# A new timetable for the work of the token tiles inside a one-core spectral vision kernel

## The chip, the cores and the metric

One core of a Trainium2 chip runs the whole kernel. The metric is the device time of one execution in microseconds (us). Group, stage and slot are the kernel's own units and are explained below; TensorE is PE in the profile, VectorE is DVE, ScalarE is ACT, GpSimd is POOL and SyncE is SP.

## The reference

Two things are computed, one behind the other, all in float32.

The first is a tower over 64 images of 64x64 pixels with 3 channels: a linear layer to 32 channels with a layer norm, then four layers, each a spectral convolution (a 2-D Fourier transform, a complex 32x32 mixing matrix for each of 24x12 kept modes, the transform back) plus a 1x1 convolution, a layer norm and (but for the last) a GELU, and at the end three small dense layers that leave one number per pixel:

```
h = layer_norm(x @ fc0_w + fc0_b, ln0_g, ln0_b)
for i in range(LAYERS):
    x1 = spectral_conv(h, w1, w2)
    x2 = einsum('bchw,oc->bohw', h, conv_w[i]) + conv_b[i]
    h = layer_norm(x1 + x2, ln_g[i], ln_b[i])
    if i < LAYERS - 1: h = gelu(h)
h = gelu(gelu(h @ fc1_w + fc1_b) @ fc2_w + fc2_b) @ fc3_w + fc3_b
```

The second works on the rows of the resulting images, which are tokens of length 64: a masked linear attention with a layer norm, and then a product-key memory. Per token and head (8 heads) two searches for the 16 best of 64 keys are combined, the 16 best of the combinations are chosen, 16 rows are gathered from a table of keys and values and added with softmax weights, and a causal softmax attention over the sums, a projection and a layer norm follow.

```
q = (x @ Wq_pk) ...; sim = einsum('pbnhd,pkhd->pbnhk', q, pk_keys)
scores, idx = top_k(sim, 16)          # for both halves
final_scores, pk_idx = top_k(scores[0][:, None] + scores[1][None, :], 16)
k = einsum('bnhk,bnhkd->bnhd', softmax(final_scores), keys_table[ind])
v = einsum('bnhk,bnhkd->bnhd', softmax(final_scores), values_table[ind])
```

## The kernel before, in words

**The tower.** The 64 images go in 8 groups of 8. A group passes through five stages, one for the first linear layer and one for each of the four layers' results. A stage begins with 25 "step slots" (16 steps and 9 more in which the pipeline drains): `y_step` (L275, or L283 and L284, PE), squares and copies (L494 and L497, ACT), sums of squares (L623, DVE), reciprocal roots (`rsqrt_batch`, DVE), scaling (L654, DVE), transposes (L296, PE), norm and GELU (L504, ACT), transposes and copies (L662, DVE) and the transform along one axis (L312, PE; L515, ACT). Then come the mode phases, in which PE transforms along the other axis (`f3`, L407), mixes the modes (`mix`, L425), and goes back (`ts` L437, `hi` L447, `t3` L459); ACT clears the even results from PSUM and DVE the odd ones (`mix`: L716, four copies for each of six chunks). These have 13 slots. The fifth stage has no modes; it has 26 slots with the three dense layers (`fc1_step` to `fc3_step`; the last result is cleared by DVE at L675). So a group has 4 x 38 + 26 = 178 slots.

**The token tiles.** The 4096 rows make 32 tiles of 128, four to a group. While the tower works on group g, the tiles of group g-1 are in work too: at the end of each slot `slot()` issues the pieces of the tiles that the timetable has put there, on every engine in the same order. After the eighth group `tail` issues what is left. In the names below a tile is given by its offset, -4 to -1 for the tiles of the last group, -5 and less for older ones; `fold7/-5` is the piece `fold7` of tile -5.

The pieces of a tile, in order:

- `PRE`: a load of its rows (`hin`, SP), eight small matrix jobs (`hT` to `sim1`) for which one PSUM bank is shared, each job waiting until the one before it has been cleared, the layer norm `ln1`, the searches `A`, `B` and `C` with five pieces each (`max0`, `find0`, `drop0`, `max1`, `find1`; L1249, L1251, L1253; DVE) with `best` and `index` between them, and the selection of indices in three parts of three pieces each (`pick0eq` to `pick2sum`; L1327, L1330, L1332; DVE). The last one writes the indices (L1335) for which POOL waits. `expw` and `norm` make the weights.
- the sums: POOL gathers 16 rows for each of 8 heads (L1094, 16 indirect DMAs a head) into two buffers, so it can be two heads ahead at most; ACT scales them in four parts (`scale00` to `scale73`, L1204), DVE adds them (`fold`, L1348; `sum`, L1354 and L1358). After `sum` the buffer is free.
- `POST`: the attention over the sums (`h1Tq` to `res2`, with the exponentials `expa`, L1213, ACT), `ln2` and the store.

**The timetable.** `tile_events` gives each piece a time in units of one stage-and-a-bit (four units make a group): the pieces of `PRE` at equal distances from 0.04 to 0.88, the sums from 0.97 to 1.97, `POST` at times of its own, all shifted by one unit from a tile to the next. Since a group has five stages and four tiles, the units fall differently on the stages for each tile. `timetable` turns times into slots by two tables of slot ends: `TIME` for the sums (how long each slot takes) and `ROOM` for all else (how much each slot is to take in; with the value 0.2 for a slot with `rsqrt_batch`, 1.0 for other steps, 2.0 for the drain, 3.5 for a slot of `mix`). Matrix jobs get a slot of their own; other pieces at most three to a slot.

## Time and profile before

| | |
|---|---|
| median of 3 runs | 6725.14 us (6715.39 to 6726.67) |
| the profiled execution's own time | 6705.22 us |
| its span | 6703.4 us, mean granted clock of PE 0.782 |
| busy: PE, PEld | 4853.9 us (72%), 3797.2 us (57%) |
| busy: DVE | 4538.7 us (68%) |
| busy: ACT | 4032.3 us (60%) |
| busy: POOL (gathers, L1094, 4096 of them) | 4097.4 us (61%) |

The span has three parts: group 0 without token work (to 566 us), seven groups with it (some 760 us each, to 5862 us, where L675 clears the last pair of rows), and the tail to 6703.4 us. The groups from the second to the seventh of these have the same order of work and all look alike in the trace; the prediction takes the one from 2057.5 to 2819.4 us, and stages 1 to 4 and the last stage are counted in it. "Alone" is said of group 0, where a stage of the tower has no token work beside it.

### The profile page before, as it was taken

How to read it: one execution, taken by the hardware profiler on the slowest of the kernel's cores; microseconds unless marked ns; L12 is line 12 of the kernel's file. 1: busy time of each engine (PE TensorE's matmuls, PEld its weight loads, DVE VectorE, ACT ScalarE, POOL GpSimd, SP SyncE). 2: the span in 40 equal slices, each digit the busy share in tenths (PEclk: the TensorE clock that was granted, in tenths of full speed). 3: DMA queues.
4: the chain of work that ended last, by engine and by line, in shares of the span. 5: the costliest groups of instructions: out<-in, count | busy, mean ns of one | idle time of the engine just before them, and what ended most of it. 6: DMA issues, size and time to landing. Idle time of an engine off the chain costs nothing.

```text
span 6703.4 us, 135996 instructions
## 1 busy us (share of the span) xinstructions
PE 4853.9 (72%) x44522; PEld 3797.2 (57%) x44522; DVE 4538.7 (68%) x14790; ACT 4032.3 (60%) x9688; POOL 4097.4 (61%) x4100
## 2 busy tenths in 40 slices
PE   8888787887777787788878787788778877711111
PEld 7865666476645676376655676377655766311111
DVE  5555777687767767688767867688776777744441
ACT  5555566766666666766667666766657666733322
POOL 0000576676666776576766776577766766577775
PEclk9898788888887788878888888878788877955555
DMA  1000122122212222122212222122212222112211
GB/s 41 23 15 19 51 64 60 51 63 60 59 53 63 62 63 60 51 61 60 64 51 56 69 62 60 44 68 62 62 52 53 70 61 59 40 53 52 52 52 42
DMA packets 182079, 362.72 MB, mean 54 GB/s; under 512 B 88000, under 2 KB 90048, under 8 KB 181184
## 3 DMA queue, kind: packets, MB, share of 16 engines
q0 software_dynamic: 131072, 268.70, 15.3%
q1 hardware_dynamic: 50256, 84.79, 4.1%
q8 instruction: 376, 6.16, 0.4%
q14 instruction: 375, 3.07, 0.2%
HBM read 351.10 MB, written 2.10 MB: 53 GB/s over the span
## 4 chain that ended last, share of the span: by engine, by line
PE 32%; DVE 27%; issue 14%; POOL 14%; ACT 9%; SPq 1%; DMA 1%; DVEq 1%; ACTq 0%; POOLq 0%
POOL ffn L1094 14%; PE psum L437 4%; PE psum L447 3%; DVE ffn L1251 3%; PE psum L312 3%; PE psum L407 3%; DVE dk L716 2%; PE psum L283 2%; ACT ffn L1204 2%; PE psum L296 2%; DVE pl L662 2%; PE psum L275 2%; DVE ffn L1249 2%; PE psum L284 2%; PE psum L425 2%
## 5 line engine op out<-in xcount | busy, mean ns | idle before, releaser
L1094 POOL DMA_INDIRECT ffn<-in_kv,ffn x4096 | 4097.2, 1000 | 2569.9 <-issue 1941.3
L1204 ACT ACTIVATE ffn<-ffn 128x128 f32<-128x128 f32 x4096 | 1299.6, 393 | 689.1 <-DMA ffn<-in_kv,ffn 686.4
L623 DVE TENSOR_REDUCE ssq<-sq 128x16 f32<-128x512 f32 x640 | 437.1, 683 | 439.2 <-ACT yz L497 411.9
L494 ACT ACTIVATE sq<-psum 128x512 f32<-128x512 f32 x640 | 379.9, 594 | 480.7 <-PE psum L284 270.1
L283 PEld LDWEIGHTS psum<-wconv,h 128*128 128x128 f32 x4096 | 551.5, 207 | 153.2 <-issue 88.7
L283 PE MATMUL psum<-wconv,h 128*128 128x128 f32 x4096 | 606.4, 295 | 29.3 <-ACT yz L497 28.1
L296 PEld LDWEIGHTS psum<-cst,yz 128*128 128x128 f32 x2560 | 311.7, 151 | 518.0 <-DVE yz L654 252.6
L1348 DVE TENSOR_TENSOR ffn<-ffn 128x1024 f32<-128x1024 f32 x256 | 313.0, 1223 | 420.6 <-ACT ffn L1204 406.5
L296 PE MATMUL psum<-cst,yz 128*128 128x128 f32 x2560 | 438.7, 298 | 214.3 <-DVE yz L654 154.4
L425 PE MATMUL psum<-xg,wm 32*64 32x32 f32 x18432 | 485.5, 273 | 135.4 <-DVE dk L716 62.8
L312 PE MATMUL psum<-cst,pl 128*128 128x96 f32 x4096 | 560.5, 284 | 14.3 <-DVE pl L662 14.3
L425 PEld LDWEIGHTS psum<-xg,wm 32*64 32x64 f32 x18432 | 466.6, 200 | 161.5 <-issue 158.5
L284 PE MATMUL psum<-xg,cst 96*128 96x512 f32 x1024 | 550.2, 620 | 0.0
L312 PEld LDWEIGHTS psum<-cst,pl 128*128 128x128 f32 x4096 | 529.9, 203 | 19.0 <-issue 12.4
L572 ACT ACTIVATE dk<-psum 32x192 f32<-32x192 f32 x768 | 372.0, 484 | 172.6 <-PE psum L425 157.5
L716 DVE COPY dk<-psum 32x192 f32<-32x192 f32 x768 | 366.6, 477 | 142.2 <-PE psum L425 114.7
L654 DVE TENSOR_TENSOR yz<-yz,rs 128x512 f32<-128x512 f32 x640 | 437.4, 683 | 2.2
L662 DVE COPY pl<-psum 128x512 f32<-128x512 f32 x512 | 349.4, 685 | 123.5 <-PE psum L312 120.5
L504 ACT ACTIVATE h<-psum,lnc 128x512 f32<-128x512 f32 x512 | 398.2, 778 | 43.5 <-PE psum L296 40.4
L497 ACT ACTIVATE yz<-psum 128x512 f32<-128x512 f32 x640 | 379.3, 593 | 0.0
L437 PE MATMUL psum<-cst,dk 128*96 128x64 f32 x1536 | 253.7, 368 | 160.8 <-DVE dk L716 100.5
L1186 ACT ACTIVATE ffn<-psum 128x512 f32<-128x512 f32 (+1 forms) x352 | 167.3, 475 | 335.8 <-DVE ffn L1282 147.6
(145 smaller groups left out, 8905.8 us busy)
## 6 DMA issues: line engine op xcount, KB each, us to landing
wm<-in_modes SPq DMA_DIRECT2D x192, 384.0 KB
ffn<-in_kv,ffn POOLq DMA_INDIRECT x4096
tower<-pl SPq DMA_DIRECT2D x512, 2.0 KB
h<-in_x SPq DMA_DIRECT2D x64, 48.0 KB
ffn<-in_consts SPq DMA_DIRECT2D x1, 1497.0 KB, 7.8
ffn<-tower SPq DMA_DIRECT2D x32, 32.0 KB
out<-ffn SPq DMA_DIRECT2D x32, 32.0 KB
cst<-in_consts SPq DMA_DIRECT2D x1, 818.0 KB, 4.4
```

The costliest lines, as they stand in the source:

```text
L283: mm(y[:, j * P:(j + 1) * P], blk, w, start=(j == 0), stop=False, skip_group_check=True)
L284: last = mm(y, fwi[0:96, (r % 2) * P:(r % 2 + 1) * P], gi[0:96, at:at + BANK], start=False, stop=True, skip_group_check=True)
L296: last = nc.tensor.transpose(t_bank[:, j * P:(j + 1) * P], z[:, j * P:(j + 1) * P], ident)
L312: last = mm(a_bank[at % 2][:, j * 96:(j + 1) * 96], p[:, j * P:(j + 1) * P], fw, start=True, stop=True)
L425: last.append(mm(out, wm[rows, w0:w0 + 64], xs[rows, x0:x0 + 32], start=True, stop=True))
L437: last = mm(out[0:96, m * 64:(m + 1) * 64], m2[:, at:at + 96], cbd2, start=True, stop=True)
L623: V.tensor_reduce(ssq[:, b * 64 + (i % 4) * 16:b * 64 + (i % 4 + 1) * 16], sq[:, (i % 2) * BANK:(i % 2 + 1) * BANK].rearrange("p (a c) -> ...
L654: V.tensor_tensor(z, z, r, ALU.mult).then_inc(s_z, 1)
L662: V.tensor_copy(pl[:, (i % 2) * BANK:(i % 2 + 1) * BANK], b_bank[i % 2]).then_inc(s_bD, 1)
L716: last = V.tensor_copy(mix_dst(m2, n, part), mix_src(src, part))
L1094: self.nc.gpsimd.indirect_dma_start(out=self.gb[:, at:at + 128], out_offset=None, in_=self.d["kv"], in_offset=bass.IndirectOffsetOnAxis(ap ...
L1204: last = A(row, row, ACT.Identity, scale=self.wt[:, n * TOPK + k:n * TOPK + k + 1])
```

## The change

`tile_events` gives tile j of a group (j = 0 to 3) a step back of 0.104 j units for `PRE` and `POST`, and of half that for the sums, so that the `PRE` of the four tiles fall at nearly the same place of stages 1 to 4, and none in the last stage. The pieces of `PRE` are no longer at equal distances but at distances in proportion to a length that `pace` gives them. The sums take 0.94 units for 8 heads, not 1. `expw` and `norm` follow `sub` at a fixed distance. `ROOM` gives less to the steps (0.6, drain 1.3, `rsqrt` 0.1, last stage 0.6, 0.7, 1.2) and more to `mix` (4.0) and `ts` (0.7). No instruction is added or removed, but for table loads of ACT, which are placed by the order of the functions.

```diff
+TOP_PACE = {"max0": 2.0, "find0": 2.5, "drop0": 2.5, "max1": 2.0, "find1": 2.8}
+PACE = {"ln1": 3.5, "best": 3.0, "index": 4.5, "sub": 0.8}
+
+
+def pace(kind):
+
+    if kind[0] in "ABC":
+        return TOP_PACE[kind[1:]]
+    return 2.2 if kind[0:4] == "pick" else PACE.get(kind, 1.2)
...
-    start, end = 0.04, 0.88
+    back = 0.104 * (tile % TILES)
+    start, end = 0.08 - back, 0.92 - back
     events = [(start - 0.03, "hin")]
-    events += [(start + (end - start) * n / len(PRE), kind) for n, kind in enumerate(PRE)]
-    events += [(0.69, "expw"), (0.73, "norm")]
+    at, step = start, (end - start) / sum(pace(kind) for kind in PRE)
+    for kind in PRE:
+        events.append((at, kind))
+        at += step * pace(kind)
+        if kind == "sub":
+            events += [(at + 0.04, "expw"), (at + 0.08, "norm")]
     for u in range(HEADS):
         for p in range(PARTS):
-            events.append((0.97 + (u + (p + 1) / PARTS) / HEADS, "scale%d%d" % (u, p)))
-        events += [(0.99 + (u + 1) / HEADS, "fold%d" % u), (1.0 + (u + 1) / HEADS, "sum%d" % u)]
-    events += [(at, kind) for kind, at in POST]
+            events.append((0.98 - back / 2 + 0.94 * (u + (p + 1) / PARTS) / HEADS, "scale%d%d" % (u, p)))
+        events += [(1.0 - back / 2 + 0.94 * (u + 1) / HEADS, "fold%d" % u), (1.01 - back / 2 + 0.94 * (u + 1) / HEADS, "sum%d" % u)]
+    events += [(at - back, kind) for kind, at in POST]
...
-ROOM = slot_ends(1.0, 2.0, 0.2, {"f3": 0.7, "mix": 3.5, "ts": 0.5, "hi": 0.7, "t3": 0.7}, (1.0, 1.5, 2.0))
+ROOM = slot_ends(0.6, 1.3, 0.1, {"f3": 0.7, "mix": 4.0, "ts": 0.7, "hi": 0.7, "t3": 0.7}, (0.6, 0.7, 1.2))
```

What the tables give, for the order that groups 2 to 7 share. Stages 1 to 4 are the four with modes. The searches stood (A, B and C of a tile one after the other) from step 18 of stage 1 to its mode mixing, from step 23 of stage 2 to the end of its mixing, in steps 0 to 6 of stage 4, and in slots 4 to 12 of the last stage; the selections behind them ran into the steps of stage 2, through half the steps of stage 3, and lay in steps 10 to 20 of stage 4 and in slots 14 to 21 of the last stage. Now search A of each tile stands in steps 20 to 23 of its stage (22 and 23 in stage 4), and B, C and the selection in the modes of that stage, with the last piece or two in the first slot of the next. Matrix jobs in the steps of stages 1 to 4 and in the last stage: 13, 15, 11, 12 and 15 before, and now 11, 16, 13, 17 and 9. `hin/-4` stood in slot 0 of stage 1 and stands in slot 5.

(The line numbers of the token pieces are 16 higher in the changed kernel: L1094 is L1110, L1249 is L1265, L1348 is L1364.)

First place: DVE between two chunks of the mixing in stage 4 (L716 clears the odd half of a chunk; L707 is its bookkeeping). Before:

```order
L716 COPY dk<-psum 32x24x8 x4
L707 REGISTER_ALU
L716 COPY dk<-psum 32x24x8 x4
L707 REGISTER_ALU
L716 COPY dk<-psum 32x24x8 x4
L707 REGISTER_ALU
L716 COPY dk<-psum 32x24x8 x4
L1347 ISA
L1348 TENSOR_TENSOR ffn<-ffn 128x1024
```

and now:

```order
L716 COPY dk<-psum 32x24x8 x4
L1363 REGISTER_ALU
L1364 TENSOR_TENSOR ffn<-ffn 128x1024
L1376 REGISTER_ALU
L1379 TENSOR_TENSOR ffn<-psum,ffn 128x512
L1382 TENSOR_REDUCE ffn<-ffn 128x4
L1269 MATCH_REPLACE ffn<-ffn 128x50 x8
L1238 REGISTER_ALU
L1265 MAX ffn<-ffn 128x8 x8
L1238 REGISTER_ALU
L707 REGISTER_ALU
L716 COPY dk<-psum 32x24x8 x4
```

Four chunks followed each other with nothing between; now a fold, the scores' mask and maximum (`s0`) and two pieces of search C stand between two of them, and there is as much between the others.

Second place: DVE at the start of stage 4's steps (L623 is the sum of squares of a step). Before:

```order
L623 TENSOR_REDUCE ssq<-sq 128x16
L1277 REGISTER_ALU
L1249 MAX ffn<-ffn 128x8 x8
L1222 REGISTER_ALU
L1251 MAX_INDEX ffn<-ffn 128x8 x8
L1222 REGISTER_ALU
L1347 REGISTER_ALU
L1348 TENSOR_TENSOR ffn<-ffn 128x1024
L1353 REGISTER_ALU
L1354 TENSOR_TENSOR ffn<-ffn 128x512
```

and now:

```order
L623 TENSOR_REDUCE ssq<-sq 128x16
L1348 TENSOR_REDUCE ffn<-ffn 128x4x8
L1238 REGISTER_ALU
L1351 CAST ffn<-ffn 128x128
L619 REGISTER_ALU
L623 TENSOR_REDUCE ssq<-sq 128x16
L619 REGISTER_ALU
L623 TENSOR_REDUCE ssq<-sq 128x16
```

The searches that filled these steps are gone from here; the end of a selection stands there, and steps with nothing between.

Third place: DVE in the tail, around the indices of tile 28, the first of the last four (L1335, now L1351, writes them; the L1348, L1354, L1358 of before, now L1364, L1370, L1374, are fold and sum of a head of tile 27). Before:

```order
L1327 TENSOR_TENSOR ffn<-ffn 128x1600
L1330 TENSOR_TENSOR ffn<-ffn 128x1600
L1332 TENSOR_REDUCE ffn<-ffn 128x4x8
L1335 CAST ffn<-ffn 128x128
L1348 TENSOR_TENSOR ffn<-ffn 128x1024
L1354 TENSOR_TENSOR ffn<-ffn 128x512
L1354 TENSOR_TENSOR ffn<-ffn 128x256
L1358 TENSOR_TENSOR ffn<-ffn 128x2x64
```

Here the sums behind L1335 are those of head 6. And now:

```order
L1357 TENSOR_TENSOR ffn<-ffn 128x128
L1370 TENSOR_TENSOR ffn<-ffn 128x512
L1370 TENSOR_TENSOR ffn<-ffn 128x256
L1374 TENSOR_TENSOR ffn<-ffn 128x2x64
L1346 TENSOR_TENSOR ffn<-ffn 128x1600
L1348 TENSOR_REDUCE ffn<-ffn 128x4x8
L1343 TENSOR_TENSOR ffn<-ffn 128x1600
L1346 TENSOR_TENSOR ffn<-ffn 128x1600
L1348 TENSOR_REDUCE ffn<-ffn 128x4x8
L1351 CAST ffn<-ffn 128x128
```

The sum ahead of these pieces is that of head 7, the last of tile 27, so the indices of tile 28 are now written behind it. For the other three tiles of the tail they stand behind `sum5`, `sum5` and `sum4` of the tile before.

## Rows read from the trace of the kernel before

**Rows 1.** The page's part 4: the chain that ended last, by engine.
```profile
PE 32%; DVE 27%; issue 14%; POOL 14%; ACT 9%; SPq 1%; DMA 1%; DVEq 1%; ACTq 0%; POOLq 0%
```

**Rows 2.** Lines of L1094 (gathers), 5853 us to the end: durations, first and last start.
```profile
L1094 POOL DMA_INDIRECT ffn<-in_kv,ffn x640: 940/944/2567, 5854.0 to 6666.5; - x160
```

**Rows 3.** DVE in order of time at 5862 us; a step of the chain behind the last gather.
```profile
5862.28 0.75 DVE L675 TENSOR_SCALAR pl<-psum,cst 128x512 f32<-128x512 f32 x1 [1.71 <-PE psum L356]
...
6672.81 0.30 DVE ffn L1358
```

**Rows 4.** Windows, tower alone (group 0): steps of a stage, its modes, last stage.
```profile
core 0: us, PE busy (x) PEld busy (x) DVE busy (x) ACT busy (x) POOL busy (x), PEclk, DMA share, GB/s
344.60:408.20 63.60, 60.40 (x442) 50.61 (x440) 41.40 (x98) 37.63 (x71) 0.00 (x0) 1.00 0.06 20
408.20:453.20 45.00, 38.94 (x729) 36.63 (x729) 19.70 (x36) 20.15 (x39) 0.00 (x0) 0.70 0.10 28
453.20:566.30 113.10, 98.82 (x546) 38.70 (x544) 49.49 (x106) 76.03 (x129) 0.00 (x0) 1.00 0.02 4
```

**Rows 5.** The same windows in a group with token work: steps and modes of stages 1 to 4, last stage.
```profile
2057.50:2148.20 90.70, 78.91 (x467) 69.71 (x467) 69.34 (x245) 59.05 (x145) 69.67 (x70) 0.74 0.25 68
2148.20:2212.30 64.10, 45.47 (x745) 42.70 (x746) 49.52 (x167) 36.72 (x97) 39.88 (x39) 0.62 0.22 59
2212.30:2294.50 82.20, 72.90 (x509) 60.07 (x507) 64.33 (x186) 62.45 (x153) 63.00 (x64) 0.98 0.24 66
2294.50:2358.20 63.70, 45.13 (x745) 41.51 (x745) 47.71 (x230) 36.54 (x97) 42.84 (x45) 0.62 0.24 67
2358.20:2445.40 87.20, 72.55 (x494) 59.93 (x492) 72.01 (x152) 59.90 (x146) 61.71 (x58) 0.92 0.21 58
2445.40:2498.10 52.70, 44.93 (x743) 41.72 (x744) 27.37 (x58) 32.39 (x81) 40.21 (x41) 0.64 0.28 76
2498.10:2610.90 112.80, 82.84 (x511) 67.57 (x509) 98.07 (x371) 69.05 (x168) 69.33 (x69) 0.85 0.19 52
2610.90:2661.80 50.90, 43.92 (x741) 39.98 (x740) 25.99 (x48) 32.63 (x83) 38.43 (x41) 0.66 0.29 78
2661.80:2819.40 157.60, 118.65 (x623) 50.90 (x621) 110.82 (x397) 114.09 (x248) 90.70 (x92) 0.93 0.16 41
```

**Rows 6.** Waits in this group: engine line <- releaser: us in total, times, longest.
```profile
POOL ffn L1094 <- DVE ffn L1358: 63.2, 11, 14.7
...
POOL ffn L1094 <- DVE ffn L1335: 30.1, 3, 12.9
...
ACT ffn L1186 <- DVE ffn L1282: 21.0, 4, 8.4
...
ACT ffn L1204 <- DMA ffn<-in_kv,ffn: 19.6, 13, 5.6
```

**Rows 7.** PE in order of time, stage 1 of this group; idle time before and releaser in brackets.
```profile
2069.95 0.39 PE L1120 MATMUL psum<-cst,ffn 128*64 128x128 f32 x1 [4.68 <-DMA ffn<-tower]
```

**Rows 8.** Groups of DVE lines in this group: xcount | busy us, mean ns | idle before.
```profile
L1251 DVE FIND_INDEX8 ffn<-ffn 128x8 uint32<-128x64 f32 (+1 forms) x192 | 36.9, 214 | 0.1
...
L1249 DVE MAX8 ffn<-ffn 128x8 f32<-128x64 f32 (+1 forms) x192 | 25.6, 206 | 4.5 <-ACT ffn L1186 3.9
L1330 DVE TENSOR_TENSOR ffn<-ffn 128x1600 f32<-128x1600 f32 (+2 forms) x16 | 19.1, 1216 | 0.1
...
L1253 DVE MATCH_REPLACE8 ffn<-ffn 128x64 f32<-128x64 f32 (+1 forms) x96 | 18.3, 203 | 0.0
```

**Rows 9.** The same with forms kept apart: the large form of the selection's products.
```profile
L1330 DVE TENSOR_TENSOR ffn<-ffn 128x1600 f32<-128x1600 f32 x8 | 14.5, 1815 | 0.0
```

**Rows 10.** DVE in order of time, mixing of stage 2: two of its six clearings.
```profile
2309.89 1.95 DVE L716 COPY dk<-psum 32x192 f32<-32x192 f32 x4 [0.18 <-DVE ffn L1249]
...
2315.40 1.94 DVE L716 COPY dk<-psum 32x192 f32<-32x192 f32 x4 [0.18 <-DVE ffn L1253]
```

**Rows 11.** Groups of ACT lines in this group: the table loads ahead of L1213.
```profile
L1213 ACT ACT_TABLE_LOAD x4 | 5.1, 1283 | 0.1
```

## The prediction

> **What bounds the kernel now.** I read the chain first, then the gathers, then the windows by stage. The chain is spread over PE, DVE, POOL and ACT [rows 1]: no engine bounds the whole, so each part needs its own reading.
>
> The tail is POOL's. From 5854.0 us the last 640 gathers run to 6667.5 (6666.5 and the last one's 0.94) [rows 2], 813.5 us for 40 heads, 20.34 us a head, with the index of the next tile always ready. Then 35.9 us of attention and layer norm follow to 6703.4. The tower had ended at 5862.3 [rows 3]. So what counts is when the tower ends and how many heads are left then.
>
> In the groups POOL has slack: 32 heads x 20.34 = 651 us of 762. There the tower sets the pace. Alone, the steps of a stage take 63.6 us with PE busy for 60.4, its modes 45.0 us with DVE busy for 19.7, the last stage 113.1 [rows 4]: 548 us for a group. With token work it is 90.7, 82.2, 87.2 and 112.8 for the steps, 64.1, 63.7, 52.7 and 50.9 for the modes, and 157.6 for the last stage, 761.9 in sum [rows 5]. Two things are to be seen. DVE is unevenly filled: busy for 98.1 us in the steps of stage 4 and 110.8 in the last stage, yet only for 27.4 and 26.0 in the modes of stages 3 and 4. And the modes take in DVE work cheaply: some 29 us more of it (27.4 and 26.0 against 49.5 and 47.7) cost 11 to 13 us.
>
> **The change, part by part**, for one group of 762 us. No piece is added or removed.
>
> *Size of what moves.* A piece of a search has 8 instructions: 192/8 = 24 `max` pieces of 1.1 us, 24 `find` of 1.5 (and loads of the values to match), 12 `drop` of 1.5 [rows 8]; with those loads about 23 us a tile. A selection is three kinds of four instructions, 19.1/4 = 4.8 us each [rows 8], 14.3 us. With `best`, `index` and `norm` a tile's movable DVE work is some 42 us, of which search A (8 us) goes to the drain steps and 34 to the modes.
>
> *Modes.* Each stage's modes now carry 34 us of this and 5 us of sums, scores and layer norms. DVE is then busy for 58 to 59 us in each, 9 to 11 more than the fullest now and 31 to 33 more than the emptiest. The law from rows 4 and 5: 19.7 busy gives 45.0 us, 27.4 gives 52.7, 48 to 49 gives 64. Beyond that the slope between those points, 0.55, gives 69.5 us, and one for one, which is what two clearings of the mixing show with only 0.2 us idle before them [rows 10], gives 74. I take 70.5: the mixing is DVE's alone, while `ts`, `hi` and `t3`, serial on PE, still have holes. Search A, ending late in the drain, is in this. 4 x 70.5 = 282 against 231.4: **+51 us**; bounds +33 (slope 0.35) and +75.
>
> *Steps.* PE's matrix jobs add about 0.83 us of PE each (72.9 - 60.4 over 15 in stage 2) [rows 4, 5]. With 11, 16, 13 and 17 jobs PE is busy for 73 to 77 us. What lies over PE's busy time is 11.8, 9.3, 14.7 and 30.0 us now. Four causes shrink: the searches in stage 4; PE's 4.7 us wait for the rows of `hin` in stage 1 [rows 7], whose load is now issued five slots later, long after the rows were stored; ACT's wait before it can clear `sim1`, whose buffer search A still reads (21.0 us in four waits) [rows 6], since a slot now lies between `find1` and `sim1` everywhere; and gathers that start late because POOL waits for indices (30.1 us in three waits, ACT then waits for the gather, 19.6 us in all) [rows 6]: the indices are now ready 8, 13, 19 and 19 slots ahead of the first `scale`. I take 7 to 9 us over PE's busy time: 81, 80, 82 and 86, 329 us against 372.9: **-44 us**. Bounds: -60 (all at 78) and -28 (only stage 4 falls, to 85).
>
> *Last stage.* DVE loses a tile's `PRE`, some 45 us of 111, and six of 15 jobs go. ACT keeps its scales (22 for 21) but loses `expa`, `expw`, their two table loads and the two back to GELU: 114 becomes about 102 us busy, against 76.0 alone in 113.1. PE falls to about 111. With 27 us over PE's busy time (39 now, 14 alone) it is 138 us against 157.6: **-20 us**; bounds -8 (ACT's scales set it) and -30.
>
> *Table loads.* They take 1.28 us each [rows 11], 12 in a group (four at L1213, two at L1209, six back to GELU). `expa` and `expw` now stand in the same modes, where nothing needs GELU: 8 loads. The 5 us are in the terms above, most of them in the last stage. The Trainium skill ("ScalarE: Activation LUTs", on table sets) says the same as a rule: batch calls by table set, and puts a switch at the load and a drain of 1.38 us, 2.66 us together; by that it would be 10.6 us a group.
>
> A group: -44 + 51 - 20 = **-13 us**, and in seven groups (the second has the same order but for older tiles) -91 us.
>
> *Tail.* `sum0/-1` now stands in slot 24 of the last stage, behind the last clearing of L675, where before the last `fold` was `fold7/-2`. POOL's gather of head 2 of tile 27 starts with it, about 3.5 us after the tower's end, and 38 heads are left: 3.5 + 38 x 20.34 + 35.9 = 812 us against 841.1 (6703.4 - 5862.3). But the indices of tile 28 are now written behind `sum7` of tile 27. From the end of a head's gather to the end of its sum is 5.6 us (6667.5 to 6673.1) [rows 2, 3]; `norm` (0.9), five selection pieces of 1.8 us [rows 9] with the cast (9.5) and the restart (1) come behind it: POOL stands for 17 us. Net **-12 us**; bounds -20 and 0. What covered this wait, a whole head of lead, is what is gone.
>
> Sum: -91 - 12 = -103 us; the profiled execution would have 6705.2 - 103 = 6602 us. The median of the runs was 20 us above it; against that I forecast 6725 - 103 = **6622 us**.
>
> **Rivals.**
>
> *The modes eat it (slower).* The searches stand in the chain of the mixing: a chunk's banks are given back only behind all pieces ahead of the clearing. If DVE work costs one for one (+75), while the steps give back only stage 4's (-28) and the last stage 8, a group is 39 us longer: 7 x 39 - 12 = +261, 6986 us. For it: DVE without idle time there [rows 10]. Against: the steps of stages 1 to 3 stand 27 to 19 us above the tower alone for reasons that the change touches. It decides from the point where steps and last stage give back less than the modes take, 51 us. In a milder form (+62, -40, -17) it is +5 a group, 6748 us. Chance 0.13.
>
> *PE's clock (slower).* The granted clock (1.00 is 2.4 GHz, 0.50 is 1.2 GHz) is 0.62 to 0.66 in the modes, and in stage 1, after the drain of the last stage and the 4.7 us wait, 0.74, with PE busy for 78.9 us [rows 5]. If longer gaps in the modes let every stage start like that, the steps cost 91 each: +35 against my sum, +22 a group, 6867 us. Against it: after the longest modes now (63.7 us) the steps had 0.92. Chance 0.03. The Trainium skill ("TensorE: Matmul & The Clock Gate", on oscillation) warns of just this, gaps on PE that send it back to half clock; by the rule this time would come, by that row not.
>
> *The gathers pace it (no change).* The sums come 6% closer, and buffers hold two heads. If in the steps ACT waits for gathers, 1.5 us for each of 8 heads, 12 us go back: -7 - 12 gives 6706 us. For it: POOL waits for buffers (63.2 us) [rows 6], so it is never far ahead. Against: 651 us of POOL in 749. Chance 0.08.
>
> *It fills well.* Steps at 78, modes at slope 0.35, last stage at 130: -57 a group at most; half of that beyond my sum gives -35, 7 x 35 + 12, 6468 us. Chance 0.10. My forecast has the rest, 0.66.
>
> **How the numbers follow.** My case alone runs from -27 to -2 a group: 6525 to 6700. The range takes in part of the better and of the no-change case: 6515 to 6715. A measurement of this kernel tells 0.2%, 13 us, from none. Faster by more: 0.66 and 0.10, and a little of the third, less the edge of the first: 0.77. Same 0.08. Slower: the milder rival, the strong one and the clock, 0.15.
>
> **What would show it.** Steps of stage 4 near 86 us with DVE busy for some 75; modes of all four stages near 70 with DVE busy for 58; the last stage near 138; the wait of L1186 (now L1202) for L1282 (now L1298) nearly gone; 8 table loads a group; in the tail one stand of POOL of some 17 us ahead of tile 28, and about 829 us from the last L675 to the end. I am wrong if the modes pass 76 us, or the steps of stages 1 to 3 stay where they are.

## The result, and the profile after

The changed kernel took 6694.07 us (median of 7 runs, 6680.5 to 6708.23) against 6723.05 us (7 runs, 6715.39 to 6731.4) in the same measurement: ratio 0.996, 95% interval 0.9947 to 0.9973. That is faster, by 29 us (0.4%) where 103 were forecast. The span of the profiled execution is 6678.7 us (6703.4 before).

Windows of the same group as in [rows 5], steps and modes of stages 1 to 4, last stage:

```profile
core 0: us, PE busy (x) PEld busy (x) DVE busy (x) ACT busy (x) POOL busy (x), PEclk, DMA share, GB/s
2042.60:2137.70 95.10, 79.99 (x455) 71.92 (x456) 63.91 (x196) 57.97 (x145) 66.17 (x68) 0.72 0.23 63
2137.70:2204.30 66.60, 43.42 (x746) 40.52 (x745) 53.31 (x212) 38.10 (x100) 25.93 (x28) 0.67 0.17 49
2204.30:2291.60 87.30, 76.07 (x520) 62.99 (x519) 67.82 (x213) 54.88 (x127) 57.99 (x59) 0.96 0.21 59
2291.60:2358.70 67.10, 44.77 (x753) 41.34 (x752) 56.30 (x216) 40.04 (x106) 41.35 (x38) 0.64 0.20 57
2358.70:2448.40 89.70, 77.59 (x493) 64.13 (x493) 67.21 (x213) 60.61 (x148) 68.87 (x69) 0.90 0.23 65
2448.40:2520.40 72.00, 46.00 (x750) 42.47 (x749) 58.93 (x219) 38.55 (x103) 46.38 (x45) 0.64 0.22 60
2520.40:2605.20 84.80, 75.68 (x517) 62.12 (x515) 64.17 (x189) 62.07 (x152) 65.29 (x65) 0.96 0.24 65
2605.20:2677.70 72.50, 47.61 (x750) 43.88 (x750) 61.83 (x244) 38.28 (x103) 48.50 (x48) 0.62 0.22 61
2677.70:2804.90 127.20, 104.98 (x595) 44.12 (x593) 70.95 (x151) 105.50 (x228) 95.23 (x97) 0.99 0.21 54
```

Read the first number behind each window against [rows 5]. The steps sum to 356.9 us for 372.9, the modes to 278.2 for 231.4, the last stage is 127.2 for 157.6: 762.3 for 761.9, no gain. DVE is level now, 53 to 62 us busy in every stage's modes and 64 to 68 in the steps.

Waits in this group (in total, times, longest), to be read against [rows 6]; then four of the kernel before that were not shown:

```profile
DVE ssq L623 <- ACT yz L497: 78.2, 39, 6.3
POOL ffn L1110 <- DVE ffn L1374: 55.4, 15, 8.3
...
PE psum L437 <- DVE dk L716: 41.9, 4, 11.4
POOL ffn L1110 <- DVE ffn L1351: 38.8, 1, 38.8
...
ACT ffn L1220 <- DMA ffn<-in_kv,ffn: 16.1, 10, 3.7
...
PE psum L312 <- DVE pl L662: 11.4, 7, 2.8
...
PE psum L1148 <- DVE ffn L1254: 6.8, 3, 4.2
...
ACT ffn L1202 <- DVE ffn L1298: 3.6, 1, 3.6
```

```profile
DVE ssq L623 <- ACT yz L497: 46.1, 22, 8.8
...
PE psum L437 <- DVE dk L716: 16.0, 2, 11.1
...
PE psum L1132 <- DVE ffn L1238: 3.1, 2, 1.7
...
PE psum L312 <- DVE pl L662: 1.8, 1, 1.8
```

Of the waits that the forecast wanted smaller, two are: ACT L1202 for L1298 3.6 us for 21.0 in [rows 6], and PE no longer waits for `hin` [rows 7]. POOL's wait for indices is not: one stand of 38.8 us, which ends 9 us into the steps of stage 2, for three with 30.1 us together in [rows 6]; ACT's wait for rows went from 19.6 to 16.1 us only, and none of it lies in stages 1 and 2. Other waits are new or longer: DVE for ACT's copy in the steps and the last stage (78.2 for 46.1), PE at the start of `ts` for the last clearing of the mixing (L437, 41.9 in four waits for 16.0 in two), PE at the transform (L312) for DVE's copy L662 (11.4 for 1.8), and PE at `h1T` (L1148) for the layer norm (6.8 for 3.1). The waits at L312 lie in the drain of stages 1 to 3, where DVE does L662 behind a piece of search A and of the sums.

The tail, by the gathers' line (idle time in its lower rows) and by L675:

```profile
L1110 POOL DMA_INDIRECT ffn<-in_kv,ffn x609: 940/944/2312, 5848.2 to 6641.7; - x153
...
  DVE ffn L1351: 16.7, 1
  DVE ffn L1374: 3.9, 4
```

```profile
L675 DVE TENSOR_SCALAR pl<-psum,cst x64: 750/751/752, 499.1 to 5847.9; 128x512 f32<-128x512 f32 x64
```

The tower ends at 5847.9 us, 14.4 earlier than in [rows 3]. From there to the end it is 830.8 us for 841.1, with one long stand of POOL, 16.7 us, before tile 28.

Table loads of ACT in the group, by the line they stand ahead of, 8 for 12:

```profile
L504 ACT ACT_TABLE_LOAD x3 | 3.8, 1283 | 0.9 <-PE psum L296 0.9
L1229 ACT ACT_TABLE_LOAD x2 | 2.6, 1283 | 0.0
L1225 ACT ACT_TABLE_LOAD x2 | 2.6, 1283 | 0.0
...
L526 ACT ACT_TABLE_LOAD x1 | 1.3, 1283 | 0.0
```

### The profile page after: what moved, and what is told of

Same layout as the page of the kernel before. It is cut to its first block, busy times and chain, and to the rows that moved or that the text cites. A ratio compares the mean times of both kernels' runs of the same rounds, so it can differ in the third digit from the quotient of the medians.

```text
span 6678.7 us, 135944 instructions
## 1 busy us (share of the span) xinstructions
PE 4767.3 (71%) x44522; PEld 3776.6 (57%) x44522; DVE 4531.0 (68%) x14790; ACT 3986.1 (60%) x9660; POOL 4103.2 (61%) x4100
## 4 chain that ended last, share of the span: by engine, by line
PE 37%; DVE 26%; POOL 14%; issue 13%; ACT 9%; DMA 1%; DVEq 0%; ACTq 0%; POOLq 0%; SPq 0%
POOL ffn L1110 14%; PE psum L312 4%; DVE dk L716 4%; PE psum L283 4%; PE psum L437 4%; PE psum L284 3%; PE psum L296 3%; DVE ffn L1267 3%; PE psum L407 2%; PE psum L303 2%; PE psum L344 2%; ACT ffn L1220 2%; DVE ffn L1265 2%; DVE ffn L1269 2%; DVE ffn L1343 2%
## 5 line engine op out<-in xcount | busy, mean ns | idle before, releaser
L1110 POOL DMA_INDIRECT ffn<-in_kv,ffn x4096 | 4103.0, 1002 | 2539.2 <-issue 1935.8
L623 DVE TENSOR_REDUCE ssq<-sq 128x16 f32<-128x512 f32 x640 | 437.0, 683 | 641.4 <-ACT yz L497 627.6
L283 PE MATMUL psum<-wconv,h 128*128 128x128 f32 x4096 | 585.1, 288 | 68.6 <-ACT yz L497 68.6
L312 PE MATMUL psum<-cst,pl 128*128 128x96 f32 x4096 | 577.6, 288 | 74.7 <-DVE pl L662 74.5
L425 PE MATMUL psum<-xg,wm 32*64 32x32 f32 x18432 | 461.1, 267 | 237.4 <-DVE dk L716 172.4
L283 PEld LDWEIGHTS psum<-wconv,h 128*128 128x128 f32 x4096 | 522.2, 198 | 189.3 <-ACT yz L497 131.1
L425 PEld LDWEIGHTS psum<-xg,wm 32*64 32x64 f32 x18432 | 443.4, 192 | 262.6 <-issue 262.3
L312 PEld LDWEIGHTS psum<-cst,pl 128*128 128x128 f32 x4096 | 542.9, 206 | 83.8 <-issue 72.4
L284 PE MATMUL psum<-xg,cst 96*128 96x512 f32 x1024 | 536.2, 605 | 0.0
L1364 DVE TENSOR_TENSOR ffn<-ffn 128x1024 f32<-128x1024 f32 x256 | 312.8, 1222 | 321.1 <-ACT ffn L1220 310.6
L437 PE MATMUL psum<-cst,dk 128*96 128x64 f32 x1536 | 253.6, 368 | 301.4 <-DVE dk L716 251.6
L654 DVE TENSOR_TENSOR yz<-yz,rs 128x512 f32<-128x512 f32 x640 | 437.3, 683 | 1.3
L437 PEld LDWEIGHTS psum<-cst,dk 128*96 128x96 f32 x1536 | 248.2, 279 | 305.1 <-issue 296.2
L662 DVE COPY pl<-psum 128x512 f32<-128x512 f32 x512 | 350.8, 685 | 101.2 <-PE psum L312 92.2
L716 DVE COPY dk<-psum 32x192 f32<-32x192 f32 x768 | 366.1, 477 | 58.8 <-PE psum L425 30.8
```

The source lines that it names most:

```text
L283: mm(y[:, j * P:(j + 1) * P], blk, w, start=(j == 0), stop=False, skip_group_check=True)
L284: last = mm(y, fwi[0:96, (r % 2) * P:(r % 2 + 1) * P], gi[0:96, at:at + BANK], start=False, stop=True, skip_group_check=True)
L312: last = mm(a_bank[at % 2][:, j * 96:(j + 1) * 96], p[:, j * P:(j + 1) * P], fw, start=True, stop=True)
L425: last.append(mm(out, wm[rows, w0:w0 + 64], xs[rows, x0:x0 + 32], start=True, stop=True))
L437: last = mm(out[0:96, m * 64:(m + 1) * 64], m2[:, at:at + 96], cbd2, start=True, stop=True)
L623: V.tensor_reduce(ssq[:, b * 64 + (i % 4) * 16:b * 64 + (i % 4 + 1) * 16], sq[:, (i % 2) * BANK:(i % 2 + 1) * BANK].rearrange("p (a c) -> ...
```

## Experiments

For all kernels the same windows were taken in the groups 3 to 6 (the first is the one above), from the first matmul of a stretch to that of the next. Means of the four groups in us:

```
                    steps 1  2     3     4    sum | modes sum | last | group
before               90.3  82.8  87.2 112.9 373.2 | 230.5 | 158.5 | 762.1
changed              94.2  87.8  90.9  85.2 358.1 | 277.2 | 127.2 | 762.4
e1_short_a           93.3  82.9  88.7  89.4 354.3 | 276.5 | 127.5 | 758.3
e2_short_c           96.8  87.6  90.3  86.6 361.3 | 253.3 | 127.2 | 741.9
e3_short_pick       100.6  87.2  90.5  83.3 361.6 | 264.7 | 127.9 | 754.2
e4_short_scale       94.3  87.8  89.3  84.9 356.3 | 276.1 | 124.0 | 756.4
e5_short_jobs        98.0  91.7  94.3  85.9 369.9 | 272.5 | 127.3 | 769.8
e6_warm              92.7  88.1  90.0  86.3 357.1 | 276.3 | 128.6 | 762.0
e7_light_mix         96.3  99.8  94.6  99.5 390.2 | 243.4 | 127.6 | 761.2
e8_old_room          97.7  97.4  91.2  84.5 370.8 | 253.5 | 171.0 | 795.3
e9_short_sums        85.3  87.7  91.7  83.6 348.3 | 263.5 | 126.2 | 738.1
e10_room_only        82.8  87.0  86.9 110.5 367.2 | 242.5 | 160.8 | 770.5
e11_drain            91.5 105.0  98.6  93.4 388.5 | 247.3 | 126.0 | 762.0
e12_tail             94.7  88.0  90.0  85.5 358.2 | 276.3 | 127.0 | 761.6
e13_ln_gap           89.5  84.8  86.2  85.0 345.5 | 290.3 | 127.3 | 763.1
e14_no_attention     89.5  80.2  89.9  88.9 348.5 | 264.6 | 124.0 | 737.2
e15_true_time        87.1  93.8  89.3  86.9 357.1 | 293.5 | 130.0 | 780.8
e16_share            85.5 105.8  92.6  89.0 372.9 | 246.5 | 138.5 | 757.9
e17_ln_early         91.9  84.5  87.4  89.1 352.9 | 276.3 | 127.0 | 756.2
e18_both             94.3  91.8  84.9  83.0 354.0 | 276.4 | 130.7 | 761.0
```

Ratios below are to the kernel before, measured beside it; the changed kernel's is 0.996.

The table has one execution of each kernel, and the executions of one kernel lie 7 to 42 us apart, 1 to 6 us a group. The changed kernel's is the fastest of its seven (6680.5 for a median of 6694.07). e12 has the same groups as the changed kernel and differs from it by up to 0.9 us in a column. So differences of a few us a group are read with care, and the medians are given beside them where the two don't agree.

**Four loads made small.** What does each engine's token work cost where the change put it?

```diff
-            self.top16(dve, kind[1:], self.sims, vals, idx, NK)
+            self.top16(dve, kind[1:], self.sims, vals, idx, NK, p == 0)   # e1: one short copy a piece
-            self.top16(dve, kind[1:], self.cand, self.cv, self.cp, CELLS)
+            self.top16(dve, kind[1:], self.cand, self.cv, self.cp, CELLS, True)   # e2: the same for C
-                    last = V.tensor_tensor(oh, oh, index, ALU.mult)   # e3: likewise eq; sum a copy
+                    last = V.tensor_tensor(oh[:, 0:1], oh[:, 0:1], index[:, 0:1], ALU.mult)
-                last = A(row, row, ACT.Identity,
+                last = A(row[:, 0:16], row[:, 0:16], ACT.Identity,   # e4
```

> The changed kernel with search A (five pieces a tile, in slots 20 to 23 of the steps) made of one short copy a piece: the search itself is left out, some 9.5 us of DVE a tile; everything else stands where it did. Theory D (the steps of stages 1 to 3 stayed at 87 to 95 us because search A now stands in their drain, in series with it): the steps of every stage fall by 6 to 9 us, to 88, 80, 82 and 77; the time by 7 x 4 x 7.5 = 210 us, to some 6480. Rival P (DVE has room in the drain; PE and ACT set the steps): the steps fall by under 2 us, the time by under 60. Rival L (a microsecond of DVE costs the same wherever it stands, about 0.7): the steps fall by 6.5 us each, which is D's number; E2 and E3 tell these two apart.

> The changed kernel with search C (five pieces a tile, in slots mix 5 to 9) made of one short copy a piece: the search itself is left out, some 9 us of DVE a tile. Rival L (level price of about 0.7 us for each us of DVE, in the modes as in the steps): the modes fall by 6 to 7 us each and the time by some 180. Theory D says nothing of it beyond the forecast's slope for the modes, between 0.55 and 1: 5 to 9 us a stage. If the modes fall by under 3, the mixing has room and the modes are paid for elsewhere.

> The changed kernel with the selection left out (comparison and product on one column of the heads, the sum a short copy): some 13 us of DVE a tile less, 10 of them in slots mix 11 to t3 3, 1.8 in mix 9 and 1.8 in slot 0 of the next steps. Rival L: 0.7 x 13 = 9 us a stage less, nearly all in the modes. If ts, hi and t3 have holes that the selection fills (what the forecast said): 13 x 0.4 = 5 us a stage.

> The changed kernel with each of the 128 scales of a head's rows by ACT done on 16 of 128 columns (the rest of the product is left out): ACT has about 0.1 us less each time, some 50 us a group. Theory D and rival L put ACT beside the path in the steps: the steps fall by under 2 us each, the last stage, where ACT is busy for 105 of 127, by 3 to 6. Rival A (ACT sets the steps, where DVE waits for its copies for 78 us a group): the steps fall by 3 us or more each.

Ratios: 0.9901 (0.9877 to 0.9924), 0.9737 (0.9702 to 0.9772), 0.9838 (0.9814 to 0.9862), 0.9951 (0.9935 to 0.9968). Search A out gave the steps 3.8 us a group of 38 us of work, where theory D asked for 6 to 9 in every stage: D fell as it was stated. Windows of its steps of stages 2, 3 and 4, ACT's wait in the first 53 us of stage 4, and PE's wait at L312 in the whole group:

```profile
2207.10:2289.00 81.90, 73.22 (x520) 60.31 (x518) 61.73 (x153) 54.60 (x127) 54.15 (x55) 1.00 0.29 60
2357.00:2446.30 89.30, 76.06 (x493) 62.61 (x492) 60.75 (x153) 60.56 (x148) 68.26 (x70) 0.92 0.34 65
2517.10:2607.70 90.60, 76.58 (x518) 63.55 (x516) 61.97 (x156) 62.43 (x152) 69.56 (x70) 0.94 0.33 64
```

```profile
ACT ffn L1220 <- DMA ffn<-in_kv,ffn: 11.5, 4, 6.1
```

```profile
PE psum L312 <- DVE pl L662: 1.4, 1, 1.4
```

DVE is busy for 6 us less in stages 2 and 3 (in stage 4 for 2). Stage 2 fell by 5.4 us, but stage 3 kept its length, and stage 4 rose by 5.8, with a longer wait for rows (7.7 us in the changed kernel). By the means of four groups stages 1 to 3 fell by 8.0 us and stage 4 rose by 4.2. So search A in the drain was not free: PE's wait at L312, 11.4 us in the changed kernel, is 1.4 without it. What it cost in stages 1 to 3 came back in half in stage 4. Search C out gave the modes 24 us of 36, 0.66 a us; the selection out gave them 12.5 of 52, 0.24 a us (and its steps rose by 3.5). So the price of DVE work differs within a stage: high in the mixing, low behind it. ACT's scales set nothing in the steps, and 3.2 us in the last stage.

**PE's load, PE's clock.**

```diff
-            for m in range(4):                      # qT, kT, s, pT, o, oT, res2
+            for m in range(1):                      # e5
+                    for _ in range({24: 1, 25: 2}.get(i, 0)):   # e6, last stage; 4 more behind it
+                        mm(bank(0), ident, ffn.keys[:, 0:512], start=True, stop=True)
```

> The changed kernel with the matrix jobs of the table attention (qT, kT, s0, s1, pT0, pT1, o0, o1, oT, res2) done for one of four blocks: three quarters of their product are left out, 33 of PE's 596 busy us a group; ACT's and DVE's copies keep their size. In the steps of stages 1, 2, 3, 4 that is 1.5, 5.0, 3.9 and 7.0 us of PE. Theory P (PE with its jobs sets the steps; the steps stand 9 to 15 us over its busy time whatever DVE does, as the run without search A says): the steps of stages 2 and 4 fall by 4 to 6 us, the last stage by 1 to 4, a group by 15 to 20, the time by 105 to 140. Rival S (a job costs the stand around it, its slot's turn through ACT or DVE and back, not its product): under 2 us a stage, the time by under 50.

> The changed kernel with seven products of 128x512 on PE whose result nobody reads, one in slot 24 and two in slot 25 of the last stage and four behind them, into a bank that is free there, so that PE does not stand for 4.7 us at the turn of the group. The granted clock in the first 30 us of stage 1 is 0.50 now, before and after the change. If the stand lets it fall: the clock in stage 1 rises from 0.72 to over 0.9, its steps fall from 95 to 87 or less, and 7 groups give 40 to 60 us. Rival: the clock falls in stage 1 itself, whose first matmuls have 32 rows and wait for ACT; then stage 1 stays at 95 and the products cost 0 to 3 us a group.

Ratios 0.9969 (0.9958 to 0.9981) and 0.9994 (0.9982 to 1.0005). With less work on PE (e5) the steps of the profiled execution are longer by 12 us a group. Steps of stage 3:

```profile
2363.50:2460.90 97.40, 81.43 (x479) 66.36 (x479) 68.17 (x213) 61.29 (x150) 74.54 (x76) 0.84 0.24 64
```

PE has 14 matmul records fewer there and is busy for 3.8 us more (81.4 for 77.6) at a granted clock of 0.84 for 0.90. The same is seen over the whole program: the ten executions of e5 had a mean clock of 0.765 to 0.773, the seven of the changed kernel 0.783 to 0.786. So the product that was left out was lost again to a lower clock; why the clock fell is not shown. Theory P fell, and the time stayed within rival S's bound, but S's own mechanism (the stand around a job) was not tested by it. The medians, 6703.41 and 6694.07 us, are too close to call the whole program slower: the intervals of the ratios overlap. In e6 (end of the last stage, then the start of stage 1):

```profile
2815.00:2831.30 16.30, 13.76 (x58) 4.32 (x54) 4.05 (x6) 9.93 (x23) 10.29 (x11) 1.00 0.20 51
2831.30:2840.00 8.70, 7.36 (x41) 6.37 (x40) 2.06 (x3) 7.49 (x21) 6.62 (x7) 0.72 0.33 83
2840.00:2850.00 10.00, 6.08 (x24) 5.16 (x25) 9.30 (x23) 6.14 (x16) 7.62 (x8) 0.50 0.24 56
2850.00:2860.00 10.00, 10.00 (x43) 8.61 (x43) 7.49 (x20) 7.07 (x18) 7.56 (x9) 0.50 0.55 173
```

PE works through the turn of the group at 1.00, and is at 0.50 within 9 us of stage 1, in which it was busy for 7.4 of 8.7. So the stand at the turn was not the only cause of the low clock in stage 1. The products were not free: the median is 6720.71 us for 6694.07, and in the profiled execution all of the loss lies ahead of the group shown, which starts at 2070.1 us for 2042.6. The Trainium skill ("TensorE: Matmul & The Clock Gate", on oscillation) names gaps as what sends PE back; closing this gap did not help here.

**The two parts, and lighter mixings.**

```diff
-ROOM = slot_ends(0.6, 1.3, 0.1, {"f3": 0.7, "mix": 4.0, "ts": 0.7, "hi": 0.7, "t3": 0.7}, (0.6, 0.7, 1.2))
+ROOM = slot_ends(1.0, 1.6, 0.3, {"f3": 1.2, "mix": 1.4, "ts": 2.2, "hi": 2.2, "t3": 1.8}, (0.6, 0.8, 0.8))     # e7
+ROOM = slot_ends(1.0, 2.0, 0.2, {"f3": 0.7, "mix": 3.5, "ts": 0.5, "hi": 0.7, "t3": 0.7}, (1.0, 1.5, 2.0))     # e8
+ROOM = slot_ends(0.35, 2.6, 0.05, {"f3": 1.8, "mix": 1.4, "ts": 2.4, "hi": 2.4, "t3": 2.0}, (0.6, 0.8, 0.8))   # e11
-    start, end = 0.08 - back, 0.92 - back
+    start, end = 0.05 - back, 0.92 - back                                    # e11, too
```

e10 is the kernel before with the changed kernel's ROOM.

> The changed kernel with other room numbers: in a stage 21 us of token DVE work stand ahead of the last clearing of the mixing now, here 10 to 12; what goes from there stands in the drain (17 to 20 us), slots 6 to 15 of the steps (11 to 17 for 5 to 8) and behind the mixing (15 to 22 for 16). Theory M (in the mixing DVE is serial and costs one for one; behind it, and in the drain, where leaving out 9.5 us gave 1.3, it has room): mix falls from 36 to some 27, the modes from 66 to 72 down to 59 to 65, the steps rise by 1 to 3 each; a group gives 20 to 28 us, the time some 150 to 190 less than the changed kernel, near 6520. Rival L (DVE costs the same everywhere, 0.7): what the modes give the steps take, the time stays within 30 of 6694.

> The changed kernel with the room numbers of before: tile tied to its stage, pieces spaced by length, but the fourth tile's search and selection fall into the last stage (70 us of token DVE work there for 23), the mixing of stages 1 to 3 holds 17 to 18 for 21, that of stage 4 nothing. Theory M: mix of stages 1 to 3 4 us less each, of stage 4 some 15 less, last stage up by 20 to 30 us: a group within 10 us of now, no measurable difference or up to 70 us slower. If the events alone made the gain, it stays at 6694; if the room numbers did, it goes back to 6725.

> The kernel before with the new room numbers alone: tiles evenly over the group, pieces spaced as before. With the old room numbers and the new events the group was 795 us (for 762 with both), so the events alone cost 33. If the two parts are a pair (the new room numbers give back what the new events cost): this one stays within 8 us of 762 a group, 6725 with 0.3%. If the new room numbers are good by themselves: a group falls by 15 to 33 us, the time to 6500 to 6620.

> The changed kernel with room numbers that put 25 to 27 us of token DVE work a stage into the drain (slots 16 to 24; 14 to 18 now), 4 to 9 into slots 6 to 15 (5 to 7 now) and 10 to 11 ahead of the last clearing of the mixing (21 now). Theory K: the mixing falls by 10 us each; the drain had room for 9.5 us at a price of 1.3, so 9 to 10 more cost 3 to 8 us a stage: a group gives 8 to 28 us, the time some 60 to 190 less than the changed kernel's. Rival (the drain's room is already used up, one for one from here): a group within 3 us of 762, as with the lightened mixing, and the time within 30 of the changed kernel's.

Ratios: 0.9911 (0.9894 to 0.9928), 1.0304 (1.0285 to 1.0324), 1.0047 (1.0033 to 1.0062), 0.9922 (0.9907 to 0.9937). The parts are a pair: the events alone lose 33 us a group, the room numbers alone 8, both together nothing. e8 missed its forecast (within 10 us a group): its last stage alone is 44 us longer, where 20 to 30 were expected, and e10 came out just over its 8 us. Mixing and what is behind it in stage 1, of the changed kernel and then of e7, with e7's steps of stage 2:

```profile
2144.50:2180.00 35.50, 17.00 (x588) 16.10 (x588) 32.25 (x174) 23.44 (x65) 20.76 (x22) 0.60 0.28 80
2180.00:2204.30 24.30, 20.93 (x109) 19.07 (x110) 17.15 (x23) 9.39 (x23) 0.00 (x0) 0.68 0.00 1
```

```profile
2143.40:2168.70 25.30, 16.53 (x582) 15.35 (x582) 21.92 (x95) 18.95 (x48) 16.83 (x19) 0.55 0.35 98
2168.70:2193.00 24.30, 20.97 (x113) 18.89 (x113) 17.50 (x28) 9.15 (x23) 1.56 (x2) 0.70 0.03 8
2193.00:2292.90 99.90, 84.88 (x525) 70.24 (x523) 79.44 (x299) 59.97 (x145) 58.78 (x61) 0.88 0.19 52
```

In the mixing DVE is busy for 32.3 of 35.5 us and for 21.9 of 25.3: 10.3 us less work, 10.2 us less time, one for one. Behind it both take 24.3 us, with DVE busy for 17 us in both. But in the profiled execution the steps took 32 of the 34 us a group that the modes gave: 12.0 in stage 2 (above: 99.9 for 87.3 us, DVE 79.4 for 67.8) and 14.3 in stage 4, but only 2.1 and 3.7 in stages 1 and 3. The steps' DVE work rose by 46 us a group in all (8, 12, 11 and 15), so a us of it cost some 0.25 in stage 1, 0.35 in stage 3 and about 1 in stages 2 and 4. Not all of this need be DVE: in stage 2 PE and ACT were busy for 8 and 5 us more too. e11 put 31 us more DVE into the steps, mostly into the drain, and they took 30 (its rival held). By the medians both kernels are faster than the changed one, e7 by 30 us (the intervals of the ratios don't touch) and e11 by 23: e7's profiled execution is the slowest of its four and the changed kernel's the fastest of its seven, so the table shows too little of this gain. It is still far from theory M's 150 to 190.

**DVE's sums; the tail.**

```diff
-            V.tensor_tensor(rows[:, 0:1024], rows[:, 0:1024], rows[:, 1024:2048], ALU.add)
+            V.tensor_tensor(rows[:, 0:16], rows[:, 0:16], rows[:, 1024:1040], ALU.add)    # e9, and two levels of sum
+    if tile == (GROUPS - 1) * TILES:                                                        # e12
+        events = [(at * (0.72 if at < 1.0 and kind[0:4] not in ("scal", "fold") and kind[0:3] != "sum" else 1), kind) for at, kind in events]
```

> The changed kernel with the sums over a head's rows on DVE (fold, and two of the three levels of sum) done on 16 columns: most of the addition is left out, some 2 us of DVE a head, 64 us a group, of which some 10 a stage stand in the steps (slots 0 to 24), 4 in the modes, 8 in the last stage. Search A out of the drain gave 1.3 us of 9.5, ACT's scales and PE's products nothing, 10 to 14 us more DVE in slots 6 to 24 cost 10 to 14. Theory K (the steps have a floor of 82 to 88 us that no engine's load sets, and DVE counts only above some 75 to 80 us of work in 90): the steps of each stage fall by under 3 us, the modes by 2 to 4, the last stage by 0 to 3; the time by 100 to 180. Rival L (0.7 us for each us of DVE in the steps): the steps fall by 7 each, the time by some 300.

> The changed kernel with the search and selection of tile 28 alone drawn together to 0.72 of their spread, so that in the tail its indices are written ahead of the last sums of tile 27; the groups are as they were. If the 17 us of POOL's stand before tile 28 were on the path: the stand goes, from the last L675 to the end it is 814 us for 831, the time 15 to 17 us less than the changed kernel's, a ratio lower by 0.0025. Rival (the drawn-together search delays the sums of tile 27 and the gathers behind them): the stand is spread over heads 3 to 6 and under 5 us are won.

Ratios 0.9719 (0.9698 to 0.974) and 0.9942 (0.9929 to 0.9954). With 56 us of DVE fewer a group (508.6 for 564.4 busy in the group shown) the steps of stages 2 and 3 stood still (-0.1, +0.8), stage 4 fell by 1.6 and stage 1 by 8.9; the modes gave 13.7. Theory K's number holds for three stages of four and for the time; that no engine's load sets the steps is not shown by it. In e12 the stand of POOL before tile 28 is gone, and from the last L675 (5849.5) to the end (6668.2) it is 818.7 us for 830.8: 12 of the 17.

**What holds the steps.** The changed kernel's PE and DVE in stage 1, in order of time (start, duration, idle time before with its releaser):

```profile
2105.68 1.03 PE L312 MATMUL psum<-cst,pl 128*128 128x96 f32 x8
2110.92 0.39 PE L1148 MATMUL psum<-cst,ffn 128*64 128x128 f32 x1 [4.21 <-DVE ffn L1254]
2111.11 0.63 PE L296 MATMUL psum<-cst,yz 128*128 128x128 f32 x2
```

```profile
2103.30 0.32 DVE L641 TENSOR_SCALAR ssq<-ssq 128x64 f32<-128x64 f32 x1
...
2106.48 0.23 DVE L647 SCALAR_TENSOR_TENSOR rs<-rt,rs 128x64 f32<-128x64 f32 x1
...
2107.95 0.22 DVE L1244 BATCH_NORM_STATS2 ffn<-ffn 128x6 f32<-128x64 f32 x1
...
2110.46 0.31 DVE L1254 TENSOR_SCALAR ffn<-ffn 128x64 f32<-128x64 f32 x1
```

`h1T` (L1148) stops PE for 4.2 us here (2.4 in stage 2, 0.2 in stage 3), and the tower's matmuls stand behind it. Its input comes from `ln1` (L1244 to L1254, 2.8 us), which the change put in slot 16, straight behind the last square root in slot 15 (L641 to L647, 3.4 us).

```diff
-PACE = {"ln1": 3.5, "best": 3.0, "index": 4.5, "sub": 0.8}
+PACE = {"ln1": 6.5, "best": 3.0, "index": 4.5, "sub": 0.8}                  # e13
-POST = [("h1Tq", 1.9), ("qT", 2.0), ...
+POST = [("store", 2.97)]                                                     # e14, the store reads h1
-TIME = slot_ends(3.5, 2.5, 3.5, {"f3": 3.0, "mix": 4.0, ...
+    steps = [2.4] * 5 + [4.5] * 3 + [4.0] * 8 + [3.9] * 4 + [2.6] * 5        # e15
+    modes = [3.4] * 2 + [6.0] * 6 + [9.5] + [5.5] * 2 + [2.9] * 2
+    final = [3.2] * 7 + [6.6] * 8 + [4.9] * 11
```

> The changed kernel with one number: the room behind ln1 is 6.5 for 3.5, so that h1T stands in slot 19 (20 in stage 4) of the steps for 17 (18), and sim1 and search B one or two places later; nothing else moves in the steps. In the trace of the changed kernel ln1 (slot 16, 2.8 us) stands on DVE directly behind the last square root of the steps (slot 15, 3.4 us), and PE waits 4.2 us at h1T in slot 17 of stage 1, 2.4 in stage 2, with the tower's matmuls behind it. Theory O (the steps of stages 1 to 3 stay long because PE's order holds the tower up at jobs whose input is not there, of which h1T is the largest): the drain of stages 1, 2 and 3 falls by 2 to 5 us each, a group by 6 to 12, the time by 40 to 80. Rival G (gathers: what the steps give back ACT spends waiting for rows in slots 5 to 10): the drain falls but slots 5 to 15 rise, and a group gives under 4 us, the time under 30.

> The changed kernel without the table attention (h1Tq to ln2, 11 of 20 matrix jobs a tile, 8 us of DVE, 10 of ACT with its two table loads; the tokens are stored as they are after the first layer norm). With PE's products of these jobs cut to a quarter nothing was won. Theory O (jobs cost as stops in PE's and ACT's order): the steps of stage 2, which lose 6 of 16 jobs, fall by 5 to 9 us, the last stage, which loses its 9, by 5 to 12; a group by 30 to 45, more than 0.5 of the DVE and ACT work taken out of the modes alone (15) accounts for. Rival G (the gathers' pace): the steps stay within 3 us, a group falls by 10 to 20.

> The changed kernel with the sums timed by how long each slot takes in its trace (steps 2.4, 4.5, 4.0, 3.9 and 2.6 us a slot, modes 3.4 to 9.5, last stage 3.2 to 6.6) in place of the table's 3.5, 2.5 and so on, which gives the steps 78.5 of 624, 96 us of 762, where they take 89. A head's gather takes 20.3 us; scales that come closer than that wait for it on ACT, with the tower's copies behind them. Theory G (in the steps ACT waits for rows, 16 us a group by the trace, 11.5 in the first 50 us of stage 4 alone once search A is out): the wait of L1220 falls under 8 us a group, the steps of stages 1, 3 and 4 fall by 2 to 4 each, a group by 6 to 12, the time by 40 to 80. Rival: ACT has room for these waits; nothing, or the modes, which take in one more scale and 1 to 2 us of sums each, rise by 1 to 2 each and the time by up to 50.

Ratios: 0.9956 (0.994 to 0.9972), 0.9699 (0.9685 to 0.9713), 1.0148 (1.0135 to 1.0161). e13, steps and modes of stages 1 and 2:

```profile
2041.50:2129.80 88.30, 76.79 (x450) 68.36 (x451) 63.98 (x196) 58.25 (x146) 66.05 (x68) 0.74 0.25 68
2129.80:2196.20 66.40, 44.38 (x750) 41.15 (x751) 53.46 (x212) 38.17 (x100) 26.56 (x28) 0.64 0.18 49
2196.20:2281.40 85.20, 76.12 (x517) 62.38 (x515) 67.75 (x213) 55.04 (x127) 56.12 (x58) 0.95 0.21 59
2281.40:2354.70 73.30, 49.34 (x757) 45.83 (x757) 58.03 (x218) 40.66 (x108) 46.02 (x42) 0.62 0.20 55
```

The steps fell by 12.6 us a group (2 to 5 in each of stages 1 to 3, as theory O said), PE no longer waits for L1254 at all, and the group still gave nothing. But not all of it is the stop, which was 6.8 us of waiting in the group shown: `sim1` and search B had moved one or two slots on, out of the steps into `f3` and the mixing. The modes took 13.1 us back, 6.1 of it in stage 2. `sim1`'s 16 matmuls (L1156, 6.5 us a group) stand there now, and the granted clock of the modes fell too (0.64 to 0.60 on average), so that PE is busy there for 197 us for 181; which of the two cost more is not shown. e14 lies between the theories: the steps of stage 2, with 6 of 16 jobs gone, fell by 7.6 us (O: 5 to 9), the last stage by 3.2 (O: 5 to 12), a group by 25 (O: 30 to 45; G: 10 to 20). e15 speaks against G: ACT's wait for rows in the group went from 16.1 us to none, and the group rose by 18 us, 16 of them in the modes, while the steps stayed (-1.0). DVE is busy in the modes for 230 us before and after and ACT for 8 us more, so why they rose is not settled. e15 moved the sums too, so it isn't a clean removal of the wait; but with no wait for rows left the steps are as long as before, so the gathers' pace was not what held them.

**A better timetable.**

```diff
-    back = 0.104 * (tile % TILES)
-    start, end = 0.08 - back, 0.92 - back
+    back = 0.08 * (tile % TILES)                                             # e16
+    start, end = 0.0 - back, 0.96 - back                                     # e16; ROOM with mix 2.0, last stage (0.6, 1.2, 0.7)
+PACE = {"ln1": 5.5, "best": 3.0, "index": 4.5, "sub": 0.8}                  # e17, e18
+    start, end = 0.0584 - back, 0.92 - back                                  # e17, e18; e18's ROOM: mix 2.5, ts 3.2, hi 2.4, t3 1.6
```

All three have the tail of e12 (with `0 < at < 1.0` as its condition).

> The changed kernel with the tiles less tightly tied (each starts 0.08 of a stage earlier for 0.104, searches spread over 0.96 for 0.84), room numbers of 2.0 for the mixing's slots for 4.0, and the tail of the run before (tile 28 drawn together). The mixing then carries 12 to 15 us of token DVE ahead of its last clearing for 21, the last stage 32 for 23, slots 6 to 15 of the steps 7 to 12 for 5 to 8. Without the sums' 11 us the last stage stood still (126.4 for 127.2), so its DVE has room. If the price is 0 there, 0.9 in the mixing and 0.7 in the steps: modes -8 each, steps +1 to +3 each, last stage +0 to +3: a group 15 to 25 us less, with the tail's 12 some 120 to 180 less than the changed kernel, near 6540. If the level price holds everywhere but in the drain: a group within 5 us of 762, the time 6660 to 6690.

> The changed kernel with the room behind ln1 5.5 for 3.5 and each tile's start 0.0216 of a stage earlier, so that hT to ln1 stand two to three slots earlier (ln1 in slot 13, between two square roots) and h1T, search A, sim1 and search B stay where they are (h1T in slot 17); tail as in the run that draws tile 28 together. With h1T moved two slots later the steps fell by 12.5 us a group (4.7, 3.0, 4.7, 0), but sim1 and search B moved into the mixing, which took 13 back. Theory O: the steps of stages 1 to 3 fall by 2 to 5 each, the modes stay within 1 of 66, 67, 72, 73: a group gives 8 to 13 us; with the tail's 12 the time is some 70 to 100 less than the changed kernel's, near 6610. Rival (the modes rise because the stage before was shorter, the gathers' pace, not because search B moved): the modes rise by 2 to 6 again and the group gives under 4.

> The run with ln1 early, and in addition the mixing lighter by some 5 us of token DVE (16 to 17 ahead of its last clearing for 21 to 23; room numbers 2.5 for 4.0, behind it 3.2, 2.4, 1.6 for 0.7), which goes behind the mixing (20 to 21 for 16), where earlier runs with 21 and 22 took 24 to 27 us for 24 to 28; nothing moves in slots 0 to 19 of the steps but one or two jobs by one slot. If 1 us costs 0.9 in the mixing and 0.3 behind it: each stage's modes fall by another 2 to 4, a group by 8 to 14, the time by 55 to 95 beyond the run with ln1 early, near 6540. Rival (the level price): within 20 us of it.

Medians 6655.15, 6650.82 and 6654.94 us, ratios 0.9911 (0.9899 to 0.9924), 0.99 (0.9883 to 0.9916), 0.99 (0.9884 to 0.9917). e17 beats both kernels; its steps of stages 2 and 3 fell by 3.3 and 3.5 us and its modes stayed (276.3 for 277.2), so e13's loss in the modes came with the pieces that it moved, not from the gathers. Against e12, which has the same tail, its median is 29 us less (6650.82 for 6679.4). It won less than theory O asked for (6.2 us a group for 8 to 13). PE in stage 1 shows why, and L675 where the tower ends, 19.5 us earlier:

```profile
2111.06 0.27 PE L1150 MATMUL psum<-cst,ffn 128*64 128x128 f32 x1
2113.46 0.66 PE L296 MATMUL psum<-cst,yz 128*128 128x128 f32 x4 [2.13 <-DVE yz L654]
```

```profile
L675 DVE TENSOR_SCALAR pl<-psum,cst x64: 750/751/752, 497.0 to 5828.4; 128x512 f32<-128x512 f32 x64
```

The 4.2 us before `h1T` are gone, and 2.1 us for the tower's own z step (L654) stand behind it; stage 4 rose by 3.9. So the stop at `h1T` was worth 9.0 us a group in stages 1 to 3 and 5.2 in all steps. e16's lighter mixing (modes -30.7) was again paid for in the steps (+14.8; stage 2 alone +18.0, where PE waited 5.8 us at `h1Tq` and 2.8 at `qT` until DVE had cleared the bank) and the last stage (+11.3); its time, 6655 us, is near what the level price forecast (6660 to 6690), not 6540. In e18 the modes of stages 1, 3 and 4 fell by 1.2 to 1.5 us against e17, those of stage 2 rose by 4.2 and its steps by 7.3: the rival, no further gain, held.

## Why the prediction was right and wrong

- **Steps** (-44) failed, the largest term: -16.0. Stage 4 gave its part (28.0 us, to 84.8 where 86 was forecast). Stages 1 to 3 together rose by 12.0 us, where the step "four causes shrink, I take 7 to 9 us over PE's busy time" had them fall by 17. It was wrong in both of its halves, and of the 28 us that are missing 12 go to the first and 16 to the second.
  - *PE's busy time.* It was 80, 76, 78 and 76 us, 309 in sum, where the forecast's steps less 8 us each leave 297. The rule of 0.83 us a job gives 69.5, 73.7, 71.2 and 74.5 us, not the "73 to 77" of the text, and it was read off stage 2 at a granted clock of 0.98. Stage 1 stood at 0.74, with 78.9 us for 13 jobs [rows 5], and stayed at 0.72.
  - *What lies over it.* 15, 11 and 12 us in stages 1 to 3, 38 in sum for 36 before: nothing shrank there. The waits that went were replaced. The change itself made two new ones on PE, and both were tested: at L312 behind search A in the drain (e1 takes 10 us of this wait away, and stages 1 to 3 fall by 8.0), and at `h1T` behind `ln1` and a square root (e17 takes it away and keeps the modes, and they fall by 9.0). In either run stage 4 took some 4 us back, and the two were not taken away together. The waits of ACT for rows, one of the four causes, were beside the path: without them the steps were as long (e15). POOL's wait for indices had not shrunk at all (38.8 for 30.1 us). What holds the rest of the steps is not settled.
- **Modes** (+51): +46.8, 66.6 to 72.5 us for 70.5, DVE 53 to 62 for 58. The mechanism is shown: one for one in the mixing (e7; 0.66 a us in e2), and a quarter for the selection, most of which stands behind it (e3). The bounds did not follow from their slopes: by the forecast's own points 0.35 gives +38 and one for one +65, not +33 and +75.
- **Last stage** (-20): -30.4, at the end of its bounds. DVE, ACT and PE fell to 71, 105 and 105 us (102 and 111 were forecast for ACT and PE), and 22 us lay over PE's busy time, not 27. e9 and e4 showed that DVE sets nothing there now and ACT little.
- **Tail** (-12): -10.3. The stand of 17 us was 16.7. But the nearness is in part luck: the forecast was 29 us of lead less 17 for the stand, and e12, without the stand, shows a lead of 22.4 and a price of 12.1.
- **Table loads**: 8 for 12, as forecast. The Trainium skill ("ScalarE: Activation LUTs", What ACT_TABLE_LOAD costs) puts a switch at 2.66 us, 1.38 of them a drain beside the load. This trace has the load (1.283 us) and not the drain: at 2148.75 us a load starts 0.02 us behind ACT's instruction before it, and the next one starts 0.01 us behind the load.
- **The sum.** With -16 for the steps and the measured modes and last stage a group comes to +0.4 for the -13 forecast. The tower's 14 us came from the first two groups with token work (716.8 and 752.9 us between their last L675, for 729.7 and 757.8; the rest gave 3 us back). So the time fell at all because of these two and the tail, not by the gain in each group that was forecast. That is the mildest form of the rival "the modes eat it": its point of decision, steps and last stage giving less than the modes take, was just met (46.4 for 46.8).
- **The other rivals.** PE's clock did not fall as feared: behind modes of 66.6, 67.1 and 72.0 us the steps of stages 2 to 4 had 0.96, 0.90 and 0.96. That the gathers pace the steps is spoken against by e15.

## What to carry to other kernels

Price the same work in every stretch before you level it: here a microsecond of DVE cost 0.7 to 1 in the mixing, a quarter behind it, and in the steps of stages 2 to 4 little up to the changed kernel's load, and above it between 0.25 and 1 by the stage. So moving work between the two full places won 30 us at most (e7, 0.5%). A wait on an engine beside the path can be long and cost nothing: look first for the job that stops the matmul engine's queue, and give the layer norm ahead of it a slot that has no other chain. After each removed stop look at where the pieces behind it went, and take the clock of the stretch from a row at that place.

## What was not expected

With less work on PE the granted clock fell and PE was busy for nearly as long (e5: 587.7 for 596.1 us in the group shown, with 33 us of product fewer by estimate, and the groups of the profiled execution 7 us longer). And groups of one kernel come in lengths that repeat: between their last L675 five groups of e7 in a row take 761.1 to 761.2 us. The kernel before has this length in two groups, and the changed kernel and e6 come within 0.2 of it in two each, with quite different timetables; their other groups lie between 755 and 767. e17 with 754 to 761 shows that this length is no floor. What makes the lengths repeat was not settled.
